# Half of a fused depthwise convolution moved from TensorE to a projection with taps on ScalarE and VectorE

## The diff under test

For batches 2 to 7 the second half of the channels no longer goes through the fused convolution. TensorE makes the plain projection into the same PSUM bank `PJ` after unit 8 (the convolution stood after units 9 and 10). ScalarE writes it into `cx` times the last tap's weight and with the bias, after unit 12. VectorE adds the three other taps, each shifted by its number of tokens, from `PJ` into `cx`: two after unit 10 and one after unit 11. The SiLU on ScalarE stands after unit 15 instead of 14, and waits for the taps; the first transpose of `u` into `PJ` stands after unit 13 instead of 12. The plain weight `winp` (64 KB) is loaded at the start.

```diff
--- before.py
+++ after.py
@@ -38,9 +38,9 @@
 PE_BTOK = 4
 PE_Z1 = 5
 PE_CONV0 = 6
-PE_CONV1 = 9
+PE_PLAIN1 = 8
 PE_OUT = 11
-PE_UT0 = 12
+PE_UT0 = 13
 PE_UT1 = 14
 ACT_UT = 0
 ACT_SKIP = 2
@@ -55,10 +55,12 @@
 ACT_Z1 = 9
 ACT_NORM = 10
 ACT_CONV0 = 11
-ACT_SILU = 14
+ACT_PLAIN1 = 12
+ACT_SILU = 15
 GATE_AT = 8
 DVE_LOG = 4
 DVE_DELTA = 8
+DVE_TAPS = (10, 10, 11)
 DVE_RES = 13
 DVE_STAT = 14
 POOL_U = 8
@@ -169,6 +171,7 @@
 
         win_nat = sb("win_nat", [P, NH, DM])
         winz = sb("winz", [P, DI])
+        winp = sb("winp", [P, P])
         id_half = sb("id_half", [P, KR])
         cw = sb("cw", [P, NH, KC])
         cb = sb("cb", [P, NH])
@@ -301,6 +304,7 @@
         s_wl = sem("late_weights_in")
         s_wx = sem("dt_b_c_weights_in")
         s_tap = sem("first_conv_taps_added")
+        s_ct = sem("later_conv_taps_added")
         s_xh = sem("first_xconv_half_ready")
         s_dlh = sem("first_delta_half_ready")
         s_idh = sem("half_ident_made")
@@ -487,7 +491,7 @@
                              .to_broadcast([P, 2 * L])).then_inc(s_C[p % NCB], 16)
 
             clear_diagonals()
-            for dst, src in ((dsk[:, :], d_skip), (wout[:, :, :], woutT), (wr_sb[:, :], wr)):
+            for dst, src in ((dsk[:, :], d_skip), (wout[:, :, :], woutT), (wr_sb[:, :], wr), (winp[:, :], winxT[:, P:DI])):
                 sp.dma_start(dst, src).then_inc(s_wl, 16)
             first = Batch(0, 0)
             c_out(first)
@@ -696,7 +700,7 @@
             turn_u(first, 1, ub_bank(1, 0))
             pe.wait_ge(s_cx, 4)
             make_ub(first, 0)
-            pe.wait_ge(s_wl, 48)
+            pe.wait_ge(s_wl, 64)
 
             def early_routing(at):
 
@@ -752,10 +756,10 @@
                                 pe.wait_ge(s_xT[2], 16)
                             pe.wait_ge(s_btc, nb.n + 1)
                         conv(n2, 0, [2 * (i - PE_CONV0), 2 * (i - PE_CONV0) + 1], CB[:, :])
-                    if i in (PE_CONV1, PE_CONV1 + 1) and b.has_two_more:
-                        if i == PE_CONV1:
-                            pe.wait_ge(s_zr, 2 * nb.n + 2)
-                        conv(n2, 1, [2 * (i - PE_CONV1), 2 * (i - PE_CONV1) + 1], PJ[:, :])
+                    if i == PE_PLAIN1 and b.has_two_more:
+                        pe.wait_ge(s_zr, 2 * nb.n + 2)
+                        nc.tensor.matmul(PJ[:, :], winp[:, :], xflat[:, bass.ds(n2.n * XS + KC - 1, L)],
+                                         start=True, stop=True).then_inc(s_conv, 1)
                     if i in (PE_OUT, PE_OUT + 1) and not b.first:
                         if i == PE_OUT:
                             if b.has_two_more:
@@ -765,7 +769,7 @@
                         out_proj(b.step(-1), CB, [2 * (i - PE_OUT), 2 * (i - PE_OUT) + 1])
                     if i == PE_UT0:
                         if b.has_two_more:
-                            pe.wait_ge(s_cx, 2 * n2.n + 2)
+                            pe.wait_ge(s_ct, (KC - 1) * nb.n)
                         else:
                             pe.wait_ge(s_zr, 2 * nb.n + 2)
                         turn_u(nb, 0, PJ)
@@ -908,6 +912,11 @@
                 act.wait_ge(s_conv, 2 * b.n + h + 1)
                 nc.scalar.activation(cx[:, h, :], bank, ACT.Identity, bias=cb[:, h:h + 1]).then_inc(s_cx, 1)
 
+            def first_tap(b):
+                act.wait_ge(s_conv, 2 * b.n + 2)
+                nc.scalar.activation(cx[:, 1, :], PJ[:, :], ACT.Identity, scale=cw[:, 1, KC - 1:KC],
+                                     bias=cb[:, 1:2]).then_inc(s_cx, 1)
+
             def skip(b):
 
                 act.wait_ge(s_xc, B if b.last else b.n + 2)
@@ -917,6 +926,7 @@
 
             def silu_x(b):
                 act.wait_ge(s_cx, 2 * b.n + 2)
+                wait(act, s_ct, (KC - 1) * (b.n - 1))
                 wait(act, s_y, b.unit(NH) - 2 * NU)
                 nc.scalar.activation(xc[:, b.par, :, :], cx[:, :, :], ACT.Silu).then_inc(s_xc, 1)
 
@@ -1028,7 +1038,7 @@
                     if not b.first and i in (ACT_UT, ACT_UT + 1):
                         u_in(b, i - ACT_UT)
                     if b.first and i == ACT_UT + 1:
-                        act.wait_ge(s_wl, 48)
+                        act.wait_ge(s_wl, 64)
                         copy_z(b, 0, Y[:, 0, :])
                         copy_z(b, 1, Y[:, 1, :])
                         silu_x(nb)
@@ -1061,9 +1071,10 @@
                     if i == ACT_CONV0 and b.has_two_more:
                         act.wait_ge(s_y, b.unit(NH))
                         copy_conv(n2, 0, CB[:, :])
+                    if i == ACT_PLAIN1 and b.has_two_more:
+                        first_tap(n2)
                     if i == ACT_SILU:
                         if b.has_two_more:
-                            copy_conv(n2, 1)
                             silu_x(n2)
                         silu_z(nb)
                     if b.before_last:
@@ -1212,6 +1223,14 @@
                 nc.vector.scalar_tensor_tensor(delta[:, b.par, :, :], sq[:, 3 % NSQ, :, :], LOG_C, relu[:, :, :],
                                                ALU.mult, ALU.add).then_inc(s_dl, 1)
 
+            def tap(b, k):
+
+                dve.wait_ge(s_cx, 2 * b.n + 2)
+                wait(dve, s_ct, (KC - 1) * (b.n - 2) + k)
+                late = KC - 1 - k
+                nc.vector.scalar_tensor_tensor(cx[:, 1, late:], PJ[:, 0:L - late], cw[:, 1, k:k + 1], cx[:, 1, late:],
+                                               ALU.mult, ALU.add).then_inc(s_ct, 1)
+
             def scan(b, i):
 
                 n = b.unit(i)
@@ -1279,6 +1298,9 @@
                         log_step(nb, i - DVE_LOG)
                     if i == DVE_DELTA:
                         make_delta(nb)
+                    for k in range(KC - 1):
+                        if i == DVE_TAPS[k] and b.has_two_more:
+                            tap(b.step(2), k)
                     if i == DVE_RES and post:
                         add_residual(b.step(-1))
                     if i == DVE_STAT and post:
```

## The program it belongs to

```python
xz = x @ W_in.T                                   # 128 -> 2 x 256
x_in, z = split(xz)
conv = depthwise_conv(x_in, conv_w, 4 taps)       # causal, along the tokens
x_conv = silu(conv + conv_b)
ssm_in = x_conv @ W_xproj.T                       # dt (1), B (16), C (16)
delta = softplus(dt_raw @ W_dt.T + b_dt)
h = exp(delta * A) * h + delta * B * x_conv       # scan over 512 tokens, 256 channels x 16 states
y = (h * C).sum(states) + x_conv * D
y = (y * silu(z)) @ W_out.T
x = layernorm(x + y)
x = layernorm(x + top1_expert(x))                 # 8 experts, 128 -> 512 -> 128, GELU
```

## Baseline

| what | value |
|---|---|
| time, median of 3 runs | 590.0 us (589.59 to 590.13) |
| profiled execution: time, span | 589.0 us, 587.2 us |
| granted TensorE clock, mean | 0.945 |
| busy: TensorE (PE) | 517.0 us, 88% |
| busy: VectorE (DVE) | 461.4 us, 79% |
| busy: GpSimd (POOL) | 448.1 us, 76% |
| busy: ScalarE (ACT) | 392.8 us, 67% |
| scans, L1223 | 256, 293.3 us, mean 1200 ns; 42.1 us idle before them, ended by UB |
| UB, L646 | 2048 matmuls, 155.9 us |
| convolution, L576, first half into CB | 48 matmul instructions, mean 618 ns, pipelined |
| convolution, L576, second half into PJ | 48 matmul instructions, mean 618 ns, pipelined |
| from 210 to 270 us: PE, DVE, ACT, POOL busy | 59.39, 53.85, 46.30, 51.24 of 60 us |

### Its profile

The page is one execution under the profiler, slowest core; times in us unless marked ns, Lnnn a source line. Parts: engine busy times, 40 slices in busy tenths (PEclk is TensorE's granted clock), DMA queues, the critical chain, the costliest instruction groups (busy, mean ns, idle before and its releaser), DMA issues. The chain is left out here.

```text
span 587.2 us, 12445 instructions
## 1 busy us (share of the span) xinstructions
PE 517.0 (88%) x4513; PEld 416.4 (71%) x4513; DVE 461.4 (79%) x749; ACT 392.8 (67%) x626; POOL 448.1 (76%) x291
## 2 busy tenths in 40 slices
PE   6868999999999999999999999799976637699980
PEld 3446787787778777777867787688865637599980
DVE  4778798988998898899889888998899417456670
ACT  4899598488848967884897588587430336377730
POOL 5266987888887988898898879889857774457773
PEclk9999999999999999999999999999978559699995
DMA  6622433524642623424342434434224121222210
GB/s 219 201 110 76 145 129 141 148 91 158 242 142 93 207 94 136 157 93 133 127 144 78 147 117 150 148 126 147 107 73 153 50 74 55 74 67 65 72 44 5
DMA packets 35261, 69.59 MB, mean 119 GB/s; under 512 B 13550, under 2 KB 21106, under 8 KB 33024
## 3 DMA queue, kind: packets, MB, share of 16 engines
q1 hardware_dynamic: 32928, 64.55, 33.3%
q0 software_dynamic: 2272, 4.24, 2.2%
HBM read 60.85 MB, written 8.37 MB: 118 GB/s over the span
## 5 line engine op out<-in xcount | busy, mean ns | idle before, releaser
L1538 POOL TENSOR_TENSOR hc<-hs,csb 128x1024 f32<-128x1024 f32 x128 | 323.4, 2539 | 72.1 <-DVE hs L1223 51.2
L1223 DVE TENSOR_TENSOR_SCAN hs<-da,UB 128x512 f32<-128x512 f32 x256 | 293.3, 1200 | 42.1 <-PE UB L646 42.1
L983 ACT ACTIVATE da<-delta,A 128x512 f32<-128x512 f32 x256 | 172.1, 717 | 44.9 <-DVE hs L1223 44.8
L646 PE MATMUL UB<-diagb,uT 64*128 64x128 f32 x2048 | 155.9, 291 | 5.7 <-DVE hs L1223 5.7
L646 PEld LDWEIGHTS UB<-diagb,uT 64*128 64x128 f32 x2048 | 130.4, 189 | 28.6 <-issue 18.6
L664 PE MATMUL Y<-ident,hc 128*128 128x128 f32 x1024 | 136.3, 277 | 0.4 <-POOL hc L1538 0.4
L664 PEld LDWEIGHTS Y<-ident,hc 128*128 128x128 f32 x1024 | 116.8, 142 | 25.6 <-issue 17.5
L1607 POOL DMA_INDIRECT out_dram<-hs,num x39 | 39.1, 1002 | 11.0 <-issue 9.0
L851 PE MATMUL Y<-w_sb,da 128*128 x312 | 42.5, 283 | 3.0 <-DVE hs L1442 3.0
L948 ACT ACTIVATE sq<-ex,logp 128x1024 f32<-128x1024 f32 x32 | 36.5, 1148 | 12.5 <-DVE sq L1206 12.3
L842 PE MATMUL UB<-hs,da 128*128 128x128 f32 x312 | 44.0, 287 | 0.0
(11 more groups left out here) (203 smaller groups left out, 579.7 us busy)
## 6 DMA issues: line engine op xcount, KB each, us to landing
csb<-C_rows SPq DMA_DIRECT2D x64, 512.0 KB, 3.7
diagb<-B_diagonals SPq DMA_DIRECT2D x15, 1024.0 KB, 6.6
hs<-sorted_tokens SPq DMA_DIRECT2D x39, 65.0 KB, 1.9
B_diagonals<-sz SPq DMA_DIRECT2D x2, 1024.0 KB, 6.2
xtok<-in_x SPq DMA_DIRECT2D x8, 256.0 KB, 3.0
w_sb<-in_w SPq DMA_DIRECT2D x1, 2048.0 KB, 9.3
diagb<-in_w SPq DMA_DIRECT2D x1, 2048.0 KB, 8.0
x<-in_xT SPq DMA_DIRECT2D x1, 1536.0 KB, 8.6
```

Of the source, the lines that this page charges most:

```text
L646: last = nc.tensor.matmul(token_rows(b.buffer(i), r, j), uT[rows, b.par, j, h, :], diagb[rows, g, j, :, at:at + 2], start=True, stop=True)
L983: nc.scalar.activation(da[:, i % NB4, a, :], delta[:, b.par, h, :], ACT.Exp, scale=A[:, h, 2 * p + a:2 * p + a + 1]).then_inc(s_a, 1)
L1223: nc.vector.tensor_tensor_scan(hs[:, i % NB4, a, :], da[:, i % NB4, a, :], UB[b.buffer(i)][:, :, :, a].rearrange("p j t -> p (j t)"), 0.0, ...
L1538: nc.gpsimd.tensor_tensor(hc[:, i % NB4, :, :], hs[:, i % NB4, :, :], csb[:, p % NCB, :, :], ALU.mult).then_inc(s_hc, 1)
```

## On the chip

Run time went down by 0.56%.

| | before | after |
|---|---|---|
| time, median | 590.0 us (588.62 to 592.19, 9 runs) | 586.72 us (586.03 to 587.94, 9 runs) |
| ratio | | 0.9944, 95% interval 0.9929 to 0.9960 |
| profiled execution: time, span | 589.0 us, 587.2 us | 587.29 us, 585.3 us |
| busy PE, DVE, ACT, POOL | 517.0, 461.4, 392.8, 448.1 us | 502.8, 471.7, 394.6, 447.8 us |
| busy from 210 to 270 us: PE, DVE | 59.39, 53.85 us | 57.34, 55.95 us |

The kernel became faster by 3.3 us, 0.56%. The page of after, its costliest groups: line, engine, operation, shapes and count, then busy us, mean ns of one, then the idle time before them and what ended it.

What follows compares the result with a forecast made beforehand. VectorE and TensorE were taken to alternate as the limit in middle batches. Five middle batches' 0.5 to 1.0 us and batch 0's about 1 us, about 1.5 to 2 off 590.0, gave 588.4 us, range 586.6 to 590.6.

Steps and rivals of the forecast that it cites:

- VectorE's idle time of 0.61 us before unit 14: Middle batches: VectorE's last of three waits for UB from TensorE, counted among the 2.22 us that the change can remove.
- VectorE's idle times cap the gain: Middle batches, after unit 8 to unit 15: of about 2.7 us taken off TensorE, no more than 2.22 us can count.
- the three idle times of 2.22 us: Middle batches: VectorE idles 0.85, 0.76 and 0.61 us before units 12, 13 and 14, waiting for UB; all can go.
- the worth of the idle times: Middle batches: closing VectorE's three waits before units 12 to 14 gains their idle time, 2.22 us, and no more.
- the taps cost 2.0 to 2.1 us: Middle batches: three taps on VectorE, 748 ns each less about 0.08 us of overlap each, in the same stretch.
- the 0.1 to 0.2 us forecast: Gain of one middle batch, idle times closed less taps added; five such batches give 0.5 to 1.0 us.
- Batch 0, 1 us forecast: Batch 0: larger idles, 1.51 and 1.58 us before units 11 and 12; 3.09 less 2.05 gains about 1 us.
- reordered work: ScalarE's moved operations, said to fall where nothing waits for them, so at no cost.
- A tap longer than at the start, the forecast's way to 598 us: Six batches: two tap groups each held up 0.8 us beside GpSimd, losing 9.6 us less the gain; held unlikely.

## Afterwards

### Why the prediction was nearly right, and half of it too small

The prediction was 588.4 us with a range of 586.6 to 590.6, and the kernel took 586.72 us. The direction was right and the time within the range, but the gain was 3.3 us where 1.6 us were forecast.

**The main cause.** In batches 1 to 5 the change takes convolution work from TensorE and puts three taps on VectorE, in a stretch where the two wait for each other. It gains because the idle times of VectorE that it closes were worth a little more than the taps that it puts there. A batch is measured here from gate to gate, the gate being VectorE's product with `sz` behind unit 8. The kernel after without its three taps took 577.91 us, and a middle batch fell from 52.68 to 50.63 us; with the taps it came to 52.34 us. With every tap issued twice the kernel took 599.25 us and a batch 54.42 us, so the taps are paid for in full. What is left is 0.34 us a batch, measured as 1.77 us from the gate of batch 1 to the last scan. With the transpose put back to its old place the kernel after took 587.09 us and a batch 52.33 us, so this doesn't hang on the moved transpose. A further 0.67 us comes from batch 0. The traces thus place 2.4 of the 3.3 us.

**Two things in the diff each suffice for it.** The kernel before with nothing changed but the place of one transpose of u, after unit 13 instead of 12, took 52.42 us a batch and 588.23 us in all, 1.5 us less than the kernel before beside it (589.7 us). The prediction never asked what that move does. It put VectorE's idle time of 0.61 us before unit 14 down to the convolution; with the transpose moved 0.17 us of it was left, so 0.44 us was the transpose. So the convolution needn't have been touched for most of what the middle batches gained. The two gains don't add: after has both and saves 0.34 us a batch, not 0.26 plus 0.35.

**VectorE's idle times cap the gain: right.** The forecast was that the three idle times of 2.22 us would go and no more, since TensorE's surplus ends in its wait for the scan of unit 15. They went, and TensorE waited 2.30 us a batch for scans, where it had waited 0.26 us: 1.02 us for the scan of unit 15, and the rest already for those of units 9 and 11.

**The size in a middle batch: the mis-sized term is the worth of the idle times.** The forecast was that the idle times are worth 2.22 us and the taps cost 2.0 to 2.1 us. The taps hold VectorE for 2.14 us (225.17 to 226.67 and 228.91 to 229.55), a little more than forecast: the second tap waits for the result of the first, so that it starts not ahead of its end but 0.11 us behind it (225.89 and 226.00). But from the gate to the scan of unit 15 the stretch went from 22.06 us (217.10 to 239.16) to 21.69 us (216.42 to 238.11), so that the gaps were worth 2.51 us. A scan behind a wait starts when the instruction ahead of it has long ended; one that isn't kept waiting starts 0.08 to 0.09 us before it ends (at 226.67 us in after, where the tap ahead of it runs to 226.75). Three gaps closed return three such overlaps, about 0.27 us. The kernel without the taps agrees: its stretch took 19.85 us (212.67 to 232.52), 2.21 us less than before, where 2.05 us of idle time were closed, two gaps whole and the third from 0.61 to 0.17 us. The prediction had taken the overlap off the taps and forgotten it for the scans. So 0.34 us a batch came for the 0.1 to 0.2 us forecast.

**Batch 0, 1 us forecast: too much.** From its scan of unit 9 to the scan of unit 5 of batch 1 it took 34.94 us in after (63.83 to 98.77) for 35.61 us before (63.15 to 98.76): 0.67 us gained. At unit 3 of batch 1 it had been 0.98 us (28.42 us from that first scan for 29.40 us). The rest was lost in a wait for ScalarE, whose reordered work the prediction had put down as not waited for. TensorE's timeline in before, and then in after:

```profile
...
96.06 0.65 PE L659 MATMUL Y<-ident,cx 128*128 128x128 f32 x4 [0.35 <-ACT yg L966]
...
```

```profile
...
96.06 0.66 PE L663 MATMUL Y<-ident,cx 128*128 128x128 f32 x4 [0.65 <-ACT yg L976]
...
```

The wait for ScalarE's copy grew by 0.30 us. That ScalarE is the limit there, the kernel after with the transpose put back shows: it was further ahead at unit 3 (28.06 us), TensorE then waited 1.01 us for the copy, and unit 5 came after the same 34.94 us. With the SiLU behind the taps, ScalarE works without a pause from its table load at 77.05 us on to that copy at 95.44 us. That its later SiLU is what makes it late is argued from the trace; it wasn't tried alone.

**A tap longer than at the start, the forecast's way to 598 us: not seen.** The 18 taps take 0.72 to 0.75 us each, those at the start 0.74 to 0.75 us, and they run beside GpSimd's products. GpSimd's timeline in after, with two products from 223.33 to 228.01 us, under the taps at 225.17 us:

```profile
...
223.33 4.68 POOL L1560 TENSOR_TENSOR hc<-hs,csb 128x1024 f32<-128x1024 f32 x2
...
```

**What stays open.** The middle batches' 1.77 us and batch 0's 0.67 us make 2.4 us, at the lower end of the measured interval (0.9960 of 590.0 us is 2.4 us less). Both come again in other traces: from unit 9 of batch 0 to the gate of batch 1 it took 47.91 to 47.92 us in the three traces with relief and taps, and 48.59 to 48.60 us in the three with the whole convolution on TensorE; from that gate to the last scan it took 331.64 to 331.70 us in the former three and 333.47 us in before. The medians differ by 3.3 us. The one trace of before belongs to an execution of 589.0 us, a microsecond under its median, and no trace of a slower one is there. Executions differ outside these stretches: the scan of unit 9 of batch 0 starts at 63.83 and 63.20 us in the two traces of the same kernel after, at 63.15 us in before and as late as 65.02 us in the kernel without taps, and what follows the last scan's start took from 141.6 to 142.7 us over eight traces. The rest may lie in such parts, but no run shows it. Nor were the taps added to the kernel before without the moved transpose, or the convolution taken off TensorE with the taps left out and the transpose in its old place.

### What to carry to other kernels

Where two engines alternate as the limit, ask for each stretch who waits, and how long: a relief is worth no more than the gaps that it closes there (here 2.05 us a batch came of 2.7 us of work taken away), and what it puts on the other engine in that stretch is paid in full once they are closed. A gap is worth its idle time and the overlap that back-to-back instructions have. And where a diff moves several things, try the cheap reorderings alone: one transpose moved behind the next input product gained 1.5 us and left the arithmetic as it was.

### What the hardware showed beside

VectorE's `delta`, of the same form and size as its log steps (`sq`) of 1.20 us, takes 3.23 us in the middle batches and 1.19 to 1.20 us in batch 0. GpSimd's timeline in before, in a middle batch:

```profile
...
218.04 2.35 POOL L1538 TENSOR_TENSOR hc<-hs,csb 128x1024 f32<-128x1024 f32 x1 [1.54 <-PE Y L664]
...
```

Its product runs until 220.39 us; `delta`, issued at 218.24 us, ends at 221.47 us, 1.08 us after that. The log steps start ahead of a product, keep their length, and the product is stretched to over 3 us. So of two such operations the one that starts first holds the other up, here until it is done. The Trainium skill, "SBUF — State Buffer", section "SBUF: two separate sides", says that a VectorE operation with two SBUF inputs and a GpSimd operation that reads SBUF exclude each other for a whole instruction. The trace agrees, with 3.23 us for 1.20. The taps, which read PSUM and only one SBUF tensor, aren't held up: they keep their 0.72 to 0.75 us beside GpSimd. These 2 us of waiting lie in the very stretch that bounds after, and weren't touched here.

At the start TensorE's clock differs from one execution to the next of the same kernel. From 10 to 30 us and from 30 to 50 us the granted clock was 0.93 and 0.81 in one trace of after, and 1.00 and 0.83 in the other. These are means of its two levels, 2.4 GHz (1.00) and 1.2 GHz (0.5). The same projection for dt took 1.98 us in the trace of before (granted clock 0.96 from 30 to 50 us) and 3.63 us in the first of after, nearly all of it at the lower level; in both, TensorE had waited 2.20 and 0.61 us for `u` shortly before. And from 50 to 63 us the granted clock was 1.00 in before, but 0.87 in the kernel before with the taps added and in the kernel after without them: eight sums into `Y` took 1.91 us in these two for 1.03 us, behind the wait of 1.78 us for ScalarE that before has too. In these two the scan of unit 9 of batch 0 started 1.7 and 1.9 us later than in before, though nothing in their code ahead of it is changed but a weight load in the second. With every tap issued twice the same eight sums took 1.91 us also once in a middle batch, right behind TensorE's wait of 1.91 us for a scan. The slack took it up: for the scan of unit 15, where TensorE waits 1.02 us in after, it then waited 0.08 us.
